# Moving one fill of a PSUM ring from the fourth step of a group to the third in a column-attention kernel

## The chip, the cores and the metric

The kernel runs on one core of one Trainium2 chip. The metric is the device time of one execution in microseconds (us); before the change it is 187.26 us, the median of three runs (186.82 to 187.31). The engines are named as the profile names them: PE is TensorE (PEld its weight loads), DVE is VectorE, ACT is ScalarE, POOL is GpSimd, SP is SyncE.

## What is computed

The input `x` is one array of 64 x 96 x 64 (s, r, c). It is normalised over 32 channel groups, and then an attention over s is made for each of the 96 columns r, with 8 heads of 32 channels. The result is added to `x`. Cut to what matters:

```python
x1 = layernorm(swapaxes(groupnorm(x), s, r), ln_g, ln_b)      # 96 x 64 x 64
gate = sigmoid(x1 @ wg + bg)
q, k, v = (x1 @ wq) / sqrt(32), x1 @ wk, x1 @ wv              # 8 heads of 32
aff = einsum('brshc,brthc->brhst', q, k) + 1e9 * (mask - 1)
w = softmax(aff, axis=-1)
out = (einsum('brhst,brthc->brshc', w, v) * gate) @ wo + bo
return x + swapaxes(out, r, s)
```

## The kernel before

**Tiles and groups.** The 96 columns are taken as 48 tiles of two columns (one in partitions 0 to 63, one in 64 to 127). Four tiles are a group (`TPG`), there are 12 groups, and two groups are one pass of the loop: the first pass and the last are written out, the ones between run in a hardware loop. The product of the weights of q and k is folded once into `wz`, so that a tile's scores are x times z with z = `wz` applied to x.

**The step of one tile.** On PE, step k of a pass issues, in this order: the scores S of tile k (line 844, four pairs of matmuls); the projection P of tile k-4 (line 767); the mix M of probabilities and v of tile k-2 (line 784); the turn back B of the mixed tile k-3 (line 793); the turn T of the shifted scores of tile k-1 (line 804); then the fills of that step. VectorE takes the row maximum of the scores (`row_max`), subtracts it (`shifts`), divides the mix (`att`), multiplies with the gate (`gated`), and after every second tile adds the two halves of the projection (`out_sum`, line 516). ScalarE takes the exponential of the turned scores (`probsT`, line 410) and copies what the fills have put in PSUM. S of the next tile waits for `shifts` of the one before; P of an even tile waits for `out_sum` of the pair before.

**The fills.** A group needs five products made in advance, one fill each: x (16 transposes of the normalised rows `xn_thrice`, line 722), z0 and z2 (two halves of z, line 701), v (32 matmuls, line 734) and gate (line 701). `fills_of` says in which step of a group each is issued: z0 in the first, z2 in the second, gate in the third, and in the fourth v of the next group and then x of the group after that.

**The ring.** Turns and fills share one ring of two halves of PSUM (`ring0`, `ring1`, two banks each). Each has an item number; even items use half 0, odd ones half 1. `FILLS` and `turn_item` give the numbers, nine per group; `AT_START` names those of the opening that stand apart, and `SKIPPED` the items that the last pass does not have. PE's wait ahead of an item is for `emptied` of the item before it on the same half, which ScalarE raises when it has copied it out; ScalarE waits for `filled`. ScalarE's queue has the same order as PE's fills: in each step first the exponential, then the copies of that step's fills. The copies of x (line 383) also wait for `scores_done` of the group's fourth tile, as they overwrite the x of that group.

**Where x comes from.** GpSimd normalises a group's rows two groups ahead, with sums by VectorE: `mean_sum` goes in the first step of a group, `variance_sum` in the second, and in the very first group one step later each (`late` = 1). Then GpSimd takes the power (line 304), writes `xn_thrice` (line 308) and its last column (line 311); the fill of x waits for that by `norm_step`.

**The tail.** After the last pass the four lagging stages of the last tiles are written out by hand in `tail`, beginning with T of tile 47. `keep_busy(free, n)` issues n matmuls of zeros of 512 columns into a bank nobody reads.

Of the kernel before, what the change touches and what calls it, by code (L numbers as in the profile page):

```python
# [41 lines left out]
TPG = 4  # L42
# [16 lines left out]
def msa_column_attention(nc, x, mask, ln_g, ln_b, wq, wk, wv, wg, bg, wo, bo, out):  # L59
# [3 lines left out]
    with ExitStack() as ctx:  # L63
        def sb(name, shape, dt=F32):
            return ctx.enter_context(nc.sbuf_tensor(name, shape, dt))

        def sem(name):
            return ctx.enter_context(nc.semaphore(name))
# [50 lines left out]
        gate = sb("gate", [P, GPI, 2 * TPG, 2, S])  # L119
# [13 lines left out]
        bank = [t[:, n, :] for t in (ring0, ring1, scores, work) for n in range(2)]  # L133
# [25 lines left out]
        emptied = [sem("emptied0"), sem("emptied1")]  # L159
# [10 lines left out]
        def positive(n):  # L170

            return not isinstance(n, int) or n > 0
# [6 lines left out]
        PRODUCT_BANKS = [bank[n] for n in (3, 4, 5, 6)]  # L179


        FILLS = {"x": 2, "z0": 4, "z2": 6, "v": 10, "gate": 17}
        AT_START = {("x", 0): 0, ("v", 0): 9, ("x", 1): 11}
        SKIPPED = [20, 22, 24, 28, 29]

        def fills_of(k, last):

            more = [[("z0", 1)], [("z2", 1)], [("gate", 0)], [("v", 1), ("x", 2)]][k % TPG]
            return [(u, k // TPG + n) for u, n in more
                    if not last or k // TPG + n < GPI]  # L190

        def place(item):

            return item % 2

        def through(it, item):

            skipped = len([m for m in SKIPPED if m < item and m % 2 == item % 2]) if isinstance(it, int) and it == ITERS - 1 else 0
            return 9 * it + item // 2 + 1 - skipped - (4 if item % 2 else 0)

        def fill_item(u, it, n):

            if isinstance(it, int) and (u, GPI * it + n) in AT_START:
                return AT_START[u, GPI * it + n] - 9 * GPI * it
            return 9 * n + FILLS[u]

        def turn_item(k):
            return 9 * (k // TPG) + 14 + 2 * (k % TPG) + k % TPG // 3

        def by_channel(row):  # L210
            return row.unsqueeze(1).broadcast_to([P, TPG, C])
# [128 lines left out]
        def _(act):  # L340
# [64 lines left out]
            def exponential(it, kn):  # L405
                n, item = TPI * it + kn, turn_item(kn)
                act.wait_ge(filled[place(item)], through(it, item))
                if positive(n - 1):
                    act.wait_ge(mixed, n - 1)
                nc.scalar.activation(probsT[:, kn % 2, :, :, :].rearrange("p r q s -> p r (q s)"),  # L410
                                     RING[place(item)][:, :, 0:2 * P], ACT.Exp).then_inc(emptied[place(item)], 1)

            def iteration(it, first, last):
                for k in range(TPI):
                    for kn in tiles_of(k, LAG_TURN, first):
                        exponential(it, kn)
                    if first and k == 0:
                        empty("v", 0, 0)
                        empty("x", 0, 1)
                        act.wait_ge(consts_kept, 2)  # L420
                    for u, n in fills_of(k, last):
                        empty(u, it, n)
# [8 lines left out]
        def _(dve):  # L431
# [106 lines left out]
            def iteration(it, first, last):  # L538
                for k in range(TPI):
# [11 lines left out]
                    if positive(j - 1):  # L551
                        two_ago = turn_item(k - 2)
                        dve.wait_ge(filled[place(two_ago)], through(it, two_ago))
# [75 lines left out]
        def _(pe):  # L629

            def keep_busy(free, n):

                for _ in range(n):
                    nc.tensor.matmul(free[:], filler[:, 0:P], filler[:], start=True, stop=True)  # L634
# [113 lines left out]
            def work_read(it, kn):  # L748

                n = TPI * it + kn  # L750
                pe.wait_ge(att_ready, n + 1)
                if positive(n):
                    pe.wait_ge(gated_ready, n)

            def project(it, kn):
                n, t = TPI * it + kn, kn % 2
                pe.wait_ge(gated_ready, n + 1)
                if isinstance(n, int) and n == 0:
                    pe.wait_ge(wo_here, 16 * 2)
                if t == 0 and positive(n):  # L760
                    pe.wait_ge(out_summed, TPI // 2 * it + kn // 2)
                pe.nop(nofuse=True)
                for h2 in range(2):
                    for part in range(2):
                        rows = slice(part * S, part * S + S)
                        for r in range(2):
                            done = nc.tensor.matmul(OUT[r * S:r * S + S, part, t * C:t * C + C],  # L767
                                                    gated[rows, kn % 2, r, h2, :],
                                                    wo_sb[rows, h2, :], start=(h2 == 0), stop=(h2 == 1))
                done.then_inc(projected, 1)  # L770

            def mix(it, kn, into):
                b, t, item = (kn // TPG) % 2, kn % TPG, turn_item(kn)
                pe.wait_ge(emptied[place(item)], through(it, item))
                if t == 0:
                    v_item = fill_item("v", it, kn // TPG)
                    if place(v_item) != place(item):
                        pe.wait_ge(emptied[place(v_item)], through(it, v_item))
                pe.nop(nofuse=True)
                for q in range(HP):  # L780
                    for h2 in range(2):
                        rows = slice(h2 * S, h2 * S + S)
                        for r in range(2):
                            done = nc.tensor.matmul(into[r * S:r * S + S, h2, q * VW:q * VW + VW],  # L784
                                                    probsT[rows, kn % 2, r, q, :],
                                                    v_sb[rows, b, r, t, q, :], start=True, stop=True)
                done.then_inc(mixed, 1)

            def turn_back(kn, into):
                for h2 in range(2):  # L790
                    for r in range(2):
                        rows = slice(r * S, r * S + S)
                        done = nc.tensor.transpose(into[:, r, h2 * S:h2 * S + S], att[rows, kn % 2, h2, :], ident[rows, rows])  # L793
                done.then_inc(att_turned, 1)

            def turn(it, kn):
                n, item = TPI * it + kn, turn_item(kn)
                pe.wait_ge(shifted, n + 1)
                pe.wait_ge(emptied[place(item)], through(it, item) - 1)
                pe.nop(nofuse=True)  # L800
                for q in range(HP):
                    for r in range(2):
                        rows = slice(r * S, r * S + S)
                        done = nc.tensor.transpose(RING[place(item)][:, r, q * S:q * S + S],  # L804
                                                   shifts[rows, kn % 2, q, :, :].rearrange("p h t -> p (h t)"),
                                                   ident[rows, rows])
                done.then_inc(filled[place(item)], 1)

            def tail():

                it = ITERS - 1
                turn(it, TPI - 1)
                work_read(it, TPI - 3)
                project(it, TPI - 4)
                mix(it, TPI - 2, MIX)
                turn_back(TPI - 3, BACK)
                mix(it, TPI - 1, LATE_MIX)
                keep_busy(bank[2], 1)
                work_read(it, TPI - 2)
                project(it, TPI - 3)  # L820
                turn_back(TPI - 2, BACK)
                pe.wait_ge(att_ready, PAIRS)
                turn_back(TPI - 1, LATE_BACK)
                project(it, TPI - 2)
                project(it, TPI - 1)

            def iteration(it, first, last):
                for k in range(TPI):
# [24 lines left out]
                    for kn in tiles_of(k, LAG_MIX, first):  # L853
                        mix(it, kn, MIX)
# [8 lines left out]
                    for u, n in fills_of(k, last):  # L863
                        fill(u, it, n)
# [6 lines left out]
            fill("z2", 0, 0)  # L871
            each_iteration(pe, iteration)
            tail()


# [21 lines left out]
```

## Time and profile before

| | |
|---|---|
| median of three runs | 187.26 us (186.82 to 187.31) |
| the profiled execution | 187.31 us |
| its span, first to last instruction | 185.5 us |
| PE, VectorE, ScalarE, GpSimd busy | 168.5, 130.2, 97.1, 82.2 us |
| mean granted clock of PE | 0.956 of full speed |

Busy times of matmuls are modelled at their ends and overlap a little, so PE's 168.5 us is not PE at its peak. The clock row of the page shows full speed but for a stretch from about 16 to 22 us, in the opening, and the last 9.5 us.

### The profile page before, as it was taken

To read this page: it belongs to the slowest core of one execution; us is meant where nothing else is said; L and a number is where in the kernel's file an instruction comes from. 1 tells how busy PE (TensorE), PEld (TensorE's weight loads), DVE (VectorE), ACT (ScalarE), POOL (GpSimd) and SP (SyncE) were. 2 spreads that over 40 slices of the span, in tenths; PEclk is the share of its full clock that TensorE was granted. 3 is DMA by queue.
4 is the path that set the end of the run, shared out by engine and by line. 5 is a ranking of instruction groups with operands and counts; after the bars stand their busy time and mean duration, and the time that the engine had idled before them with its cause. 6 is when DMAs were issued, how large, how long until landed. Compare 5 with 4: busy or idle time off the path is not lost.

```text
span 185.5 us, 9936 instructions
## 1 busy us (share of the span) xinstructions
PE 168.5 (91%) x4092; PEld 113.6 (61%) x4092; DVE 130.2 (70%) x349; ACT 97.1 (52%) x176; POOL 82.2 (44%) x117
## 2 busy tenths in 40 slices
PE   7898964999999999999999999999999999998781
PEld 2576332476685766674847667658476676665661
DVE  0465551669778769678798796877877958798551
ACT  0303224766666574755765757666657576642500
POOL 8411384284925635537448365383573620010100
PEclk9996599999999999999999999999999999999955
DMA  4930000000000010010010100100101001010011
GB/s 132 246 46 4 0 0 0 4 5 4 4 18 17 7 28 9 4 28 0 0 28 0 28 0 0 28 0 2 26 0 28 0 0 32 4 32 4 0 32 34
DMA packets 3942, 3.85 MB, mean 21 GB/s; under 512 B 1472, under 2 KB 3392, under 8 KB 3920
## 3 DMA queue, kind: packets, MB, share of 16 engines
q1 hardware_dynamic: 3248, 2.69, 6.4%
q10 hardware_dynamic: 640, 0.81, 1.9%
q8 instruction: 17, 0.28, 0.6%
q0 software_dynamic: 32, 0.03, 0.1%
q14 instruction: 5, 0.04, 0.1%
HBM read 1.96 MB, written 1.57 MB: 19 GB/s over the span
## 4 chain that ended last, share of the span: by engine, by line
PE 72%; DVE 9%; issue 7%; DMA 4%; POOL 2%; ACT 2%; ACTq 1%; DVEq 0%; POOLq 0%
PE ring L701 14%; PE scores L844 12%; PE work L784 10%; PE work L767 8%; PE ring L734 6%; PE work L793 6%; PE ring L804 5%; PE ring L722 5%; DMA x_sb<-in_x 4%; DVE att L493 2%; DVE out_sum L516 2%; PE ring L634 2%; DVE shifts L554 1%; PE ring L682 1%; DVE row_max L544 1%
## 5 line engine op out<-in xcount | busy, mean ns | idle before, releaser
L544 DVE TENSOR_REDUCE row_max<-scores 128x8 f32<-128x512 f32 x48 | 33.2, 692 | 31.6 <-PE scores L844 31.2
L410 ACT ACTIVATE probsT<-ring 128x512 f32<-128x512 f32 x48 | 28.6, 598 | 38.3 <-PE ring L804 38.3
L554 DVE TENSOR_TENSOR shifts<-scores,row_max 128x512 f32<-128x512 f32 x48 | 33.0, 687 | 1.7
L844 PE MATMUL scores<-z_sb,x_tz 64*64 64x256 f32 x192 | 31.1, 400 | 2.1 <-DVE z_sb L622 1.5
L784 PE MATMUL work<-v_sb,probsT 64*64 64x33 f32 x1504 | 31.2, 219 | 0.4 <-issue 0.3
L844 PE MATMUL scores<-z_sb,x_zt 64*64 64x256 f32 x192 | 31.1, 401 | 0.0
L388 ACT ACTIVATE z_sb<-ring 128x512 f32<-128x512 f32 x46 | 25.0, 595 | 8.9 <-PE ring L701 8.9
L767 PEld LDWEIGHTS work<-wo_sb,gated 64*64 64x64 f32 x768 | 19.3, 138 | 16.3 <-issue 13.7
L784 PEld LDWEIGHTS work<-v_sb,probsT 64*64 64x64 f32 x1504 | 28.0, 135 | 1.2 <-issue 1.0
L844 PEld LDWEIGHTS scores<-z_sb,x_tz 64*64 64x64 f32 x192 | 9.6, 131 | 29.7 <-issue 29.1
L701 PE MATMUL ring<-x_zt,wz 64*128 64x512 f32 x46 | 24.8, 619 | 1.8 <-ACT x_tz L383 1.5
L767 PE MATMUL work<-wo_sb,gated 64*64 64x64 f32 x768 | 21.7, 229 | 4.6 <-DVE out_sum L516 3.0
L286 POOL TENSOR_TENSOR x_sb<-x_sb,out_sum 128x256 f32 (+1 forms) x11 | 8.0, 732 | 39.3 <-DVE out_sum L516 39.3
L701 PE MATMUL ring<-x_tz,wz 64*128 64x512 f32 x46 | 25.0, 624 | 0.0
L804 PE MATMUL ring<-ident,shifts 64*128 64x64 f32 x384 | 19.8, 223 | 0.0
L493 DVE TENSOR_TENSOR att<-work,recip 128x256 f32<-128x256 f32 x47 | 19.6, 417 | 0.0
L304 POOL TENSOR_TENSOR ln_rstd<-ln_var,minus_half 128x4 f32<-128x4 f32 x11 | 11.2, 1014 | 15.6 <-DVE ln_var L477 14.9
L506 DVE SCALAR_TENSOR_TENSOR gated<-gate,work 128x256 f32<-128x256 f32 x47 | 17.8, 379 | 0.0
L401 ACT ACTIVATE gate<-ring,half_bg 128x512 f32<-128x512 f32 x24 | 15.2, 685 | 4.3 <-PE ring L701 4.3
L394 ACT ACTIVATE v_sb<-ring 128x512 f32<-128x512 f32 x24 | 13.0, 595 | 7.2 <-PE ring L734 7.2
L308 POOL TENSOR_TENSOR xn_thrice<-xn,ln_rstd 128x756 f32<-128x756 f32 x11 | 15.9, 1448 | 1.6 <-POOL ln_rstd L304 1.3
L300 POOL TENSOR_TENSOR xn<-xn,ln_neg 128x256 f32<-128x256 f32 x11 | 6.7, 613 | 21.4 <-DVE ln_neg L469 21.4
(122 smaller groups left out, 306.7 us busy)
## 6 DMA issues: line engine op xcount, KB each, us to landing
out_y<-x_sb SPq DMA_DIRECT2D x22, 64.0 KB, 2.0
x_sb<-in_x ACTq DMA_DIRECT2D x2, 256.0 KB, 4.7
x_sb<-in_x SPq DMA_DIRECT2D x2, 256.0 KB, 5.8
x_sb<-in_x SPq DMA_DIRECT2D x2, 128.0 KB, 6.4
x_sb<-in_x ACTq DMA_DIRECT2D x2, 128.0 KB, 7.0
out_y<-x_sb SPq DMA_DIRECT2D x4, 32.0 KB, 2.2
wqk_in<-in_L_conv_wq SPq DMA_DIRECT2D x1, 64.0 KB, 7.1
wqk_in<-in_L_conv_wk SPq DMA_DIRECT2D x1, 64.0 KB, 7.0
```

Source lines behind the costliest of these rows:

```text
L308: nc.gpsimd.tensor_tensor(xn_thrice[:, :, :, 0:LAST], xn[:, :, 0:LAST].unsqueeze(2).broadcast_to([P, TPG, 3, LAST]), ln_rstd[:].unsqueeze( ...
L388: copied = nc.scalar.activation(z_sb[:, b, int(u[1]) + row, :], src[:, row, :], ACT.Copy)
L410: nc.scalar.activation(probsT[:, kn % 2, :, :, :].rearrange("p r q s -> p r (q s)"), RING[place(item)][:, :, 0:2 * P], ACT.Exp).then_inc(e ...
L493: nc.vector.tensor_tensor(att[:, kn % 2, :, :].rearrange("p h (q a) -> p h q a", a=A), by_head[:, :, :, 0:A], recip[:, kn % 2, :, :].unsqu ...
L506: nc.vector.scalar_tensor_tensor(out=gated[:, kn % 2, :, :, :].rearrange("p r h s -> p r (h s)"), in0=gate[:, b, :, :, :].rearrange("p (r ...
L544: nc.vector.reduce_max(maxima, by_head, axis=AXIS.X).then_inc(max_ready, 1)
L554: nc.vector.tensor_tensor(shifts[:, k % 2, :, :, :].rearrange("p q h t -> p h q t"), by_head, maxima.unsqueeze(3).broadcast_to([P, 2, HP, S]),
L701: done = nc.tensor.matmul(into[:, row, :], weights(rows, row), kept[rows, n % 2, :], start=True, stop=True)
L767: done = nc.tensor.matmul(OUT[r * S:r * S + S, part, t * C:t * C + C], gated[rows, kn % 2, r, h2, :], wo_sb[rows, h2, :], start=(h2 == 0), ...
L784: done = nc.tensor.matmul(into[r * S:r * S + S, h2, q * VW:q * VW + VW], probsT[rows, kn % 2, r, q, :], v_sb[rows, b, r, t, q, :], start=T ...
L804: done = nc.tensor.transpose(RING[place(item)][:, r, q * S:q * S + S], shifts[rows, kn % 2, q, :, :].rearrange("p h t -> p (h t)"), ident[ ...
L844: done = nc.tensor.matmul(scores[r * S:r * S + S, h2, 0:HP * S].rearrange("p (q t) -> p q t", q=HP), X_TOK[h2][rows, b, c:c + S], z_sb[row ...
```

## The change

The fill of x moves from the fourth step of a group, where it stood behind v, to the third, where it stands behind gate. The item numbers follow: x, which had 9n + 2 for its group n, gets 9n + 0, v gets 9n + 11 instead of 9n + 10, and the turn of a group's third tile has the number after it, so that within the loop the halves still alternate. The list of skipped items follows too. The mix of a group's first tile waits for v's copy in every case, as the two are now on different halves. And `tail` gets three matmuls of zeros behind the turn of tile 47.

```diff
-        FILLS = {"x": 2, "z0": 4, "z2": 6, "v": 10, "gate": 17}
-        AT_START = {("x", 0): 0, ("v", 0): 9, ("x", 1): 11}
-        SKIPPED = [20, 22, 24, 28, 29]
+        FILLS = {"x": 0, "z0": 4, "z2": 6, "v": 11, "gate": 17}
+        AT_START = {("v", 0): 9, ("x", 1): 11}
+        SKIPPED = [18, 22, 24, 27, 29]
...
-            more = [[("z0", 1)], [("z2", 1)], [("gate", 0)], [("v", 1), ("x", 2)]][k % TPG]
+            more = [[("z0", 1)], [("z2", 1)], [("gate", 0), ("x", 2)], [("v", 1)]][k % TPG]
...
         def turn_item(k):
-            return 9 * (k // TPG) + 14 + 2 * (k % TPG) + k % TPG // 3
+            return 9 * (k // TPG) + 14 + 2 * (k % TPG) + k % TPG // 2
...
                     v_item = fill_item("v", it, kn // TPG)
-                    if place(v_item) != place(item):
-                        pe.wait_ge(emptied[place(v_item)], through(it, v_item))
+                    pe.wait_ge(emptied[place(v_item)], through(it, v_item))
...
                 it = ITERS - 1
                 turn(it, TPI - 1)
+                keep_busy(bank[2], 3)
                 work_read(it, TPI - 3)
```

On PE, in the first group of the first pass, the x of group 2 stood between the last matmuls of v and the scores of tile 4:

```order
L734 MATMUL ring<-wv_sb,x_tz 64x128 x2
L734 MATMUL ring<-wv_sb,x_zt 64x128 x2
L722 MATMUL ring<-ident,xn_thrice 128x64 [waits emptied0,norm_step]
L722 MATMUL ring<-ident,xn_thrice 128x64 x15
L844 MATMUL scores<-z_sb,x_tz 64x256 [waits emptied1,shifted]
L844 MATMUL scores<-z_sb,x_tz 64x256
```

After the change it stands between gate (`wg_sb`) and the scores of tile 3, with the same waits, and v follows in the next step:

```order
L701 MATMUL ring<-x_zt,wg_sb 128x512 [waits emptied1]
L701 MATMUL ring<-x_tz,wg_sb 128x512
L722 MATMUL ring<-ident,xn_thrice 128x64 [waits emptied0,norm_step]
L722 MATMUL ring<-ident,xn_thrice 128x64 x15
L844 MATMUL scores<-z_sb,x_tz 64x256 [waits shifted]
L844 MATMUL scores<-z_sb,x_tz 64x256
```

So x is ahead of one more tile's scores, mix, turn back and turn than it was.

On ScalarE, in the same group, the two copies of x move ahead of one exponential (`probsT`) and the copies of v:

```order
 L410 ACTIVATE probsT<-ring 128x512
 L401 ACTIVATE gate<-ring,half_bg 128x8x64 x2
+L383 ACTIVATE x_zt<-ring 128x512
+L383 ACTIVATE x_tz<-ring 128x512
 L410 ACTIVATE probsT<-ring 128x512
 L394 ACTIVATE v_sb<-ring 128x16x32 x2
-L383 ACTIVATE x_zt<-ring 128x512
-L383 ACTIVATE x_tz<-ring 128x512
 L410 ACTIVATE probsT<-ring 128x512
```

What moved is the pair of x copies alone; what was ahead of them now queues behind them.

On PE in the tail, the turns of tiles 46 and 47 and the projection of tile 44 stood like this:

```order
L804 MATMUL ring<-ident,shifts 128x64 [waits shifted,emptied1]
L804 MATMUL ring<-ident,shifts 128x64 x7
L804 MATMUL ring<-ident,shifts 128x64 [waits shifted,emptied0]
L804 MATMUL ring<-ident,shifts 128x64 x7
L767 MATMUL work<-wo_sb,gated 64x64 [waits out_summed,gated_ready,att_ready]
```

Now both turns are on ring half 0, and the three matmuls of zeros stand behind them:

```order
L803 MATMUL ring<-ident,shifts 128x64 [waits shifted,emptied0]
L803 MATMUL ring<-ident,shifts 128x64 x7
L803 MATMUL ring<-ident,shifts 128x64 [waits shifted,emptied0]
L803 MATMUL ring<-ident,shifts 128x64 x7
L634 MATMUL ring<-filler 128x512 x3
L767 MATMUL work<-wo_sb,gated 64x64 [waits out_summed,gated_ready,att_ready]
```

The first turn's wait changed from half 1 to half 0, so the second one waits for the half that the first has just filled.

## Rows read from the trace of the kernel before

**Rows 1.** The page, busy shares and costliest groups (busy us, mean ns).

```profile
PE 168.5 (91%) x4092; PEld 113.6 (61%) x4092; DVE 130.2 (70%) x349; ACT 97.1 (52%) x176; POOL 82.2 (44%) x117
...
L410 ACT ACTIVATE probsT<-ring 128x512 f32<-128x512 f32 x48 | 28.6, 598 | 38.3 <-PE ring L804 38.3
```

**Rows 2.** The waits view: who waited for whom, us, times, longest.

```profile
DVE row_max L544 <- PE scores L844: 31.2, 37, 4.5
...
PE work L767 <- DVE out_sum L516: 3.0, 8, 1.0
...
PE ring L701 <- ACT x_tz L383: 1.5, 2, 1.3
```

**Rows 3.** Timeline of PE, first group (start us, duration us).

```profile
37.43 0.43 PE L844 MATMUL scores<-z_sb,x_tz 64*64 64x256 f32 x2
...
40.23 0.71 PE L722 MATMUL ring<-ident,xn_thrice 64*128 64x64 f32 x16
40.87 0.43 PE L844 MATMUL scores<-z_sb,x_tz 64*64 64x256 f32 x2
```

**Rows 4.** Timeline of GpSimd: last column of `xn_thrice`, groups 2 and 3.

```profile
39.92 0.20 POOL L311 COPY xn_thrice<-bias_tok 128x8 f32<-128x8 f32 x1
...
48.69 0.20 POOL L311 COPY xn_thrice<-bias_tok 128x8 f32<-128x8 f32 x1
```

**Rows 5.** Timeline of VectorE, fifth step (idle before it and its releaser in brackets).

```profile
42.45 0.42 DVE L465 TENSOR_REDUCE ln_sum<-xn 128x4 f32<-128x256 f32 x1 [0.16 <-POOL xn L295]
```

**Rows 6.** Timeline of PE, fourth step of the second group: S, P, M, v.

```profile
49.71 0.43 PE L844 MATMUL scores<-z_sb,x_tz 64*64 64x256 f32 x2
...
50.19 0.41 PE L767 MATMUL work<-wo_sb,gated 64*64 64x64 f32 x16
50.42 0.62 PE L784 MATMUL work<-v_sb,probsT 64*64 64x33 f32 x32
...
51.49 0.33 PE L734 MATMUL ring<-wv_sb,x_tz 64*64 64x128 f32 x2
```

**Rows 7.** Timeline of ScalarE, same step: copies of gate and of x.

```profile
49.83 1.27 ACT L401 ACTIVATE gate<-ring,half_bg 128x512 f32<-128x512 f32 x2 [0.33 <-PE ring L701]
...
53.64 0.60 ACT L383 ACTIVATE x_zt<-ring 128x512 f32<-128x512 f32 x1
54.12 0.62 ACT L383 ACTIVATE x_tz<-ring 128x512 f32<-128x512 f32 x1
```

**Rows 8.** The chain that ended last: fillers in the opening, a copy, its matmuls.

```profile
10.58 1.51 PE work L634 x7
...
32.53 1.09 ACT z_sb L388 x2
33.76 1.13 PE ring L701 x4
```

**Rows 9.** Timeline of VectorE, fourth step of the second group.

```profile
50.44 0.69 DVE L544 TENSOR_REDUCE row_max<-scores 128x8 f32<-128x512 f32 x1 [0.85 <-PE scores L844]
```

**Rows 10.** Timeline of PE, third step of the third group: S and P.

```profile
58.84 0.43 PE L844 MATMUL scores<-z_sb,x_tz 64*64 64x256 f32 x2
...
59.70 0.46 PE L767 MATMUL work<-wo_sb,gated 64*64 64x64 f32 x16 [0.20 <-DVE out_sum L516]
```

**Rows 11.** Timeline of PE, the tail: turns, projection, last mix, last projections.

```profile
173.56 0.70 PE L804 MATMUL ring<-ident,shifts 64*128 64x64 f32 x16
175.31 0.46 PE L767 MATMUL work<-wo_sb,gated 64*64 64x64 f32 x16 [1.05 <-DVE out_sum L516]
...
176.80 1.08 PE L784 MATMUL scores<-v_sb,probsT 64*64 64x33 f32 x32
...
180.42 1.13 PE L767 MATMUL work<-wo_sb,gated 64*64 64x64 f32 x32 [0.73 <-DVE gated L506]
```

**Rows 12.** Windows: length, busy us of PE, PEld, DVE, ACT, POOL, clock, DMA.

```profile
25.80:29.20 3.40, 1.54 (x40) 1.26 (x40) 1.94 (x3) 1.08 (x2) 3.24 (x5) 1.00 0.00 0
...
176.00:185.50 9.50, 4.82 (x114) 3.67 (x107) 3.15 (x10) 0.00 (x0) 0.45 (x1) 0.50 0.13 32
```

## The prediction

> **What bounds the kernel now.** I read four views. The page's busy shares say that PE (TensorE) is busy 91% of the span [rows 1], so what moves PE's stream moves the end. The waits view says who is late: VectorE waits for PE's scores 37 times, 31.2 us in all, while PE waits for VectorE's `out_sum` 3.0 us in all and for the copied x only twice, 1.5 us, both in the opening [rows 2]. So nowhere in the loop does the product z0 wait for the x that feeds it; an earlier x repays nothing there. Third, PE's timeline, step by step, where a step is one tile: scores S, projection P, mix M, turn back B, turn T, then the fills of that step. Measured from S, P starts at +0.48, M at +0.71, the v fill at +1.78 [rows 6], without a gap. Last, PE, ScalarE and the clock at the end of the program.
>
> One wait does recur. In a group's third step P waits for `out_sum` of the second: S at 58.84, P at 59.70, that is +0.86 instead of +0.48 [rows 10, 6], 0.38 us per group. VectorE's second step carries the extra sum of squares. It starts at its scores, so the wait hangs on that step alone. The change leaves it.
>
> **Part 1, the first group: x must be ready a step earlier, and is not.** PE reaches the new place of x for group 2 where it now starts S of tile 3, at 37.43 [rows 3]. The fill waits for GpSimd's last piece of `xn_thrice`, which ends at 39.92 + 0.20 = 40.12 [rows 4]. The statistics behind it are taken in VectorE's second and third steps of this group (`late` = 1), which the diff leaves alone, so 40.12 stays. That these GpSimd times are true is borne out by VectorE: its `ln_sum` at 42.45 waits 0.16 us for the next pieces of the same chain [rows 5]. Before, x came behind the v matmuls and started at 40.23, just after the data [rows 3]: the wait was hidden under scores 3 and v. Now nothing hides it, since scores 3 stands behind x in PE's order. So x starts at 40.23 again, S of tile 3 at 40.87 instead of 37.43. From S of tile 3 to S of tile 4 took 40.87 - 37.43 = 3.44 with x, whose own part is 40.87 - 40.23 = 0.64; without it 2.80. The v wait of part 2 adds 0.17 here, so S of tile 4 comes at 43.84, 2.97 late. VectorE's 0.16 us wait for GpSimd goes, as GpSimd is not later: **+2.8** (2.6 to 3.0).
>
> **Part 2, groups 1 to 9: v now waits for the copies of x.** The 16 transposes of x cost the same 0.64 in the third step as in the fourth. Moved too is ScalarE's pair of copies. They must wait for the scores of the fourth step (`scores_done`), and v, two ring items later, needs the same ring half, so it waits until x is copied out. Take the trace's tile 7, S at 49.71. ScalarE's gate copies start at 49.83 and last 1.27 [rows 7], so end at 51.10; with x in between the new S comes at 49.71 + 0.64 = 50.35 and the gate copies end at new S + 0.75. The scores are done at S + 0.73 (row_max at 50.44 [rows 9]). The copies of x take 53.64 to 54.12 + 0.62, 1.10 us [rows 7]: they end near S + 1.89. From a copy's end to the matmul it frees: 33.76 - (32.53 + 1.09) = 0.14 [rows 8]. v can start at S + 2.03, and wants S + 1.78: 0.25 us. In group 0 gate is long copied, the scores decide, and the wait is the 0.17 used above. Queued behind the waiting v on PE are the next scores, and VectorE waits for those; nothing in the next steps takes the delay back, since they start from S. Nine groups: 9 x 0.25 = **+2.25**. Bounds: 0, if some of this handover is shorter than the modelled ends say, and 9 x 0.35 = 3.1, if the exponential, queued behind x on ScalarE, slips too. A gain here needs the rival below.
>
> GpSimd's data come in time here: for group 3 they ended at 48.69 + 0.20 = 48.89 [rows 4], and the new x would start where tile 7's S stood, at 49.71 [rows 6], 0.8 us later. The added wait in `mix` asks for a v that was copied a group ago: 0.
>
> **Part 3, the tail.** Two things. First, `turn_item` and the skipped items now put the turns of both last tiles on ring half 0; before, tile 46 had half 1. Back to back they started at 173.56 and took 0.70 [rows 11]. Now the last turn waits until ScalarE has read the one before: T ends near 173.97, the exponential takes 0.60 [rows 1], the handover 0.14 [rows 8], so T starts at about 174.75 and ends at 175.16. Three fillers of 1.51/7 = 0.22 us each [rows 8] end at 175.81, and P of tile 44, which started at 175.31 after a gap of 1.05 [rows 11], is pushed by 0.5: the gap no longer covers turn and fillers. Second, the clock. From 176.0 on PE was granted 0.50, its 1.2 GHz level [rows 12], after that gap; the fillers are there to fill it. At 2.4 GHz the mix of tile 47 takes 0.62 instead of 1.08, the last two projections 2 x 0.23 (50.42 - 50.19) instead of 1.13 [rows 6, 11]; that is 1.1, and about 0.5 more for the mix, the projection and the turns between them: 1.6 if the clock holds to the end. The most it could be is half of the 4.82 us that PE was busy there, 2.4 [rows 12]; the least 0. I take that it holds, as PE's work between the gaps grows by 0.65 us: 0.5 - 1.6 = **-1.1** (-1.9 to +0.5).
>
> **Sum**, against the profiled execution, 187.31 us with what lies around its span of 185.5: 187.31 + 2.8 + 2.25 - 1.1 = 191.26. The median before is 187.26, 0.05 lower: 191.2.
>
> **The rivals.**
> (a) The clock falls anyway in the tail: the turn and the fillers cost 0.5 and nothing comes back. 187.31 + 2.8 + 2.25 + 0.5 = 192.9. For it: the wait for the exponential opens a gap of its own. Against it: more dense work than before.
> (b) v does not wait in the loop, the handover being shorter: 187.31 + 2.8 - 1.1 = 189.0.
> (c) The stall of group 0 is hidden, if GpSimd's chain really ends some 2.7 us sooner: 187.31 + 2.25 - 1.1 = 188.5. Against it the 0.16 us wait [rows 5].
> (d) The other side, faster: VectorE, not PE, sets the pace of a group. Then the extra 0.64 us in the third step lets VectorE catch up, the v wait costs nothing, and the 0.38 us before P goes in nine groups, 3.4 us: 187.31 + 2.8 - 1.1 - 3.4 = 185.6. It decides from the point where VectorE carries its lag from one step into the next. Against it: VectorE waited for the scores in 37 of 48 steps [rows 2], so it enters most steps with nothing left over.
> (e) The stall of 2.8 us in group 0 brings the clock down there. The low stretch of the tail made 4.82 us of PE's work out of some 2.4 [rows 12]; that again here gives 191.26 + 2.4 = 193.7. Against it: from 25.8 to 29.2 PE was busy 1.54 of 3.40 us and the clock stayed 1.00 [rows 12]. The Trainium skill, "TensorE: Matmul & The Clock Gate", section "Why this matters for your kernels", says that pauses between matmul bursts in mid-kernel make the clock drop; by that rule (e) would be the result. This trace does not agree at gaps of about 1.3 us, and shows none of 2.8.
>
> **How the numbers follow.** Forecast 0.50, (a) 0.20, (b) 0.10, (c) 0.07, (d) 0.08, (e) 0.05. About 0.3%, 0.56 us, is what a measurement of this kernel can tell from no change. Faster by more than that is (d), 0.08. Within it are the low edges of (b) and (c), where the tail also gives its most: 0.07. Slower: 0.85. The range runs from the forecast's low end with (b) and (c), 188.4, to (a) with part 2 near its upper bound, 193.2; it leaves out (d), (e) and some edges.
>
> **What would show it.** In the changed kernel's PE timeline a gap of about 2.8 us ahead of the first x in the loop, ending at 40.2; S of tile 4 near 43.7. In later groups the v fill at S + 2.0, behind ScalarE's x copies. In the tail a turn, an exponential, a turn, three fillers, and a granted clock of 1.00 beyond 181 us. Wrong it would be if x of group 2 started before 39 us, if v kept its +1.78, or if P of the third steps came at +0.48.

## The result, and the profile after

The changed kernel takes 195.29 us (median of four runs, 194.09 to 196.26) against 187.28 us: a ratio of 1.0373, with a 95% interval of 1.0322 to 1.0424. Over all its 23 executions on record the median is 194.46. Ratios here and below are taken over the faster executions alone, those within 1.5% of the fastest of their kernel, so they can differ from the quotient of the medians beside them. The forecast was 191.2, the range ended at 193.2. The profiled execution took 193.29 us with a span of 191.5, 6.0 more than the span before; it is the third lowest of the 23.

The page of the changed kernel, the busy row and the row of PE's clock in 40 slices (tenths of full speed):

```profile
PE 170.4 (89%) x4095; PEld 115.4 (60%) x4095; DVE 129.8 (68%) x349; ACT 98.0 (51%) x176; POOL 82.0 (43%) x117
...
PEclk9996699966999999999999999999999999999995
```

The first row answers to [rows 1]. The second has a second dip, in the two slices from about 38 to 48 us, that the kernel before did not show there.

PE's timeline around the first x in the loop, which answers to [rows 3]:

```profile
36.67 0.59 PE L701 MATMUL ring<-x_tz,wg_sb 64*128 64x512 f32 x1
40.18 1.12 PE L722 MATMUL ring<-ident,xn_thrice 64*128 64x64 f32 x16 [2.93 <-POOL xn_thrice L311]
41.23 0.69 PE L844 MATMUL scores<-z_sb,x_tz 64*64 64x256 f32 x2
...
42.13 1.02 PE L783 MATMUL work<-v_sb,probsT 64*64 64x33 f32 x32
...
45.68 0.60 PE L844 MATMUL scores<-z_sb,x_tz 64*64 64x256 f32 x2
```

PE waits 2.93 us for GpSimd's `xn_thrice`, as forecast. But the transposes of x then take 1.12 instead of 0.71, and a mix 1.02 instead of 0.62: PE now runs at its lower clock. S of tile 4 comes at 45.68, not at 43.7.

Windows of the same trace (length, busy us of PE, PEld, DVE, ACT, POOL, granted clock, DMA):

```profile
37.00:39.00 2.00, 0.26 (x2) 0.00 (x0) 0.86 (x4) 1.26 (x2) 1.51 (x2) 1.00 0.01 4
39.00:40.00 1.00, 0.00 (x0) 0.00 (x0) 0.00 (x0) 0.00 (x0) 1.00 (x2) 0.64 0.00 0
40.00:46.00 6.00, 5.82 (x104) 5.12 (x108) 2.12 (x5) 1.71 (x4) 2.21 (x4) 0.50 0.01 3
46.00:47.00 1.00, 1.00 (x56) 0.82 (x48) 0.42 (x1) 1.00 (x2) 0.00 (x0) 0.94 0.00 0
47.00:186.00 139.00, 132.78 (x3656) 91.71 (x3649) 108.15 (x285) 82.96 (x146) 60.26 (x81) 1.00 0.05 12
186.00:191.50 5.50, 1.13 (x32) 0.97 (x32) 1.28 (x5) 0.00 (x0) 0.45 (x1) 0.51 0.12 28
```

The clock falls in the slice from 39 to 40, in the middle of the stall, stays at 0.50 (1.2 GHz) until 46, and then holds to 186.

S of tiles 16 and 40 in the kernel before, which bound six quiet groups, and then in the changed kernel, both from PE's timeline:

```profile
78.64 0.43 PE L844 MATMUL scores<-z_sb,x_tz 64*64 64x256 f32 x2 [0.23 <-issue]
...
152.24 0.43 PE L844 MATMUL scores<-z_sb,x_tz 64*64 64x256 f32 x2
```

```profile
83.57 0.43 PE L844 MATMUL scores<-z_sb,x_tz 64*64 64x256 f32 x2
...
158.30 0.41 PE L844 MATMUL scores<-z_sb,x_tz 64*64 64x256 f32 x2
```

That is (152.24 - 78.64) / 6 = 12.27 us a group before and (158.30 - 83.57) / 6 = 12.46 after. With S of tile 4 at 40.87 [rows 3] and 45.68, the 6.0 us of the span come together so: +4.81 up to tile 4, +0.12 from there to tile 16 (83.57 - 78.64 = 4.93), +1.13 from 16 to 40 (158.30 - 152.24 = 6.06), and nothing more behind it. (The +0.12 is smaller than what this stretch varies by from trace to trace; see part 2 below.) The prediction had 2.8, 2.25 for the whole loop, and -1.1 for the tail.

One group of the loop, PE's timeline of tiles 22 and 23 (third and fourth step) in the changed kernel; it answers to [rows 6, 10]:

```profile
101.55 0.43 PE L844 MATMUL scores<-z_sb,x_tz 64*64 64x256 f32 x2
...
102.48 0.46 PE L767 MATMUL work<-wo_sb,gated 64*64 64x64 f32 x16 [0.27 <-DVE out_sum L516]
...
103.49 0.41 PE L803 MATMUL ring<-ident,shifts 64*128 64x64 f32 x8
103.74 0.65 PE L701 MATMUL ring<-x_zt,wg_sb 64*128 64x512 f32 x1
...
104.88 0.71 PE L722 MATMUL ring<-ident,xn_thrice 64*128 64x64 f32 x16
105.52 0.43 PE L844 MATMUL scores<-z_sb,x_tz 64*64 64x256 f32 x2
...
107.48 0.33 PE L734 MATMUL ring<-wv_sb,x_tz 64*64 64x128 f32 x2
```

v starts at S + 1.96 (107.48 - 105.52); it was S + 1.78. The forecast was 2.03. P of the third step still waits for `out_sum`, at S + 0.93.

ScalarE's timeline in the same place, which answers to [rows 7]:

```profile
104.95 1.27 ACT L401 ACTIVATE gate<-ring,half_bg 128x512 f32<-128x512 f32 x2 [0.33 <-PE ring L701]
106.25 0.60 ACT L383 ACTIVATE x_zt<-ring 128x512 f32<-128x512 f32 x1
106.74 0.59 ACT L383 ACTIVATE x_tz<-ring 128x512 f32<-128x512 f32 x1
```

The copies of x follow those of gate at once and end at 106.74 + 0.59 = 107.33; v starts 0.15 later.

### The profile page after: what moved, and what is told of

It is laid out like the page before. It is cut to its first block, busy times and chain, and to the rows that moved or that the text cites. A ratio compares the mean times of both kernels' runs of the same rounds, so it can differ in the third digit from the quotient of the medians.

```text
span 191.5 us, 9938 instructions
## 1 busy us (share of the span) xinstructions
PE 170.4 (89%) x4095; PEld 115.4 (60%) x4095; DVE 129.8 (68%) x349; ACT 98.0 (51%) x176; POOL 82.0 (43%) x117
## 3 DMA queue, kind: packets, MB, share of 16 engines
HBM read 1.96 MB, written 1.57 MB: 18 GB/s over the span
## 4 chain that ended last, share of the span: by engine, by line
PE 67%; DVE 10%; issue 9%; POOL 4%; DMA 4%; ACT 2%; ACTq 1%; DVEq 1%; POOLq 0%
PE ring L701 12%; PE scores L844 11%; PE work L783 9%; PE work L767 7%; PE ring L734 7%; PE work L792 5%; PE ring L803 5%; PE ring L722 4%; DMA x_sb<-in_x 4%; DVE att L493 2%; DVE shifts L554 2%; DVE out_sum L516 2%; PE ring L634 2%; POOL xn_thrice L308 2%; DVE row_max L544 1%
## 5 line engine op out<-in xcount | busy, mean ns | idle before, releaser
L844 PE MATMUL scores<-z_sb,x_tz 64*64 64x256 f32 x192 | 31.6, 404 | 1.6 <-DVE z_sb L622 1.5
L844 PEld LDWEIGHTS scores<-z_sb,x_tz 64*64 64x64 f32 x192 | 10.4, 135 | 21.9 <-issue 20.8
L803 PE MATMUL ring<-ident,shifts 64*128 64x64 f32 x384 | 20.5, 226 | 0.7 <-issue 0.7
L803 PEld LDWEIGHTS ring<-ident,shifts 64*128 64x128 f32 x384 | 16.3, 141 | 1.4 <-issue 1.2
```

Source lines behind the costliest of these rows:

```text
L844: done = nc.tensor.matmul(scores[r * S:r * S + S, h2, 0:HP * S].rearrange("p (q t) -> p q t", q=HP), X_TOK[h2][rows, b, c:c + S], z_sb[row ...
```

## The experiments

Each table row below is a median against the kernel before on the same chip; the kernel before there took 188.3 to 188.5 us. Over its 29 runs the time went from 185.56 to 190.38, and time and mean granted clock ran against each other (correlation -0.78, worked out from the runs). Two medians of four executions of the changed kernel, 195.29 and 194.14, differ by 1.15 us, twice what the prediction took for the noise. So a median of four is good to about a microsecond, and a trace is compared by stretches.

| kernel | us | before there | ratio, 95% interval |
|---|---|---|---|
| changed kernel again | 194.14 | 188.41 | 1.0327, 1.0250 to 1.0403 |
| + early statistics | 190.06 | 188.41 | 1.0095, 1.0047 to 1.0144 |
| + matmuls of zeros in the stall | 191.83 | 188.41 | 1.0200, 1.0139 to 1.0260 |
| - its three in the tail | 195.10 | 188.41 | 1.0361, 1.0285 to 1.0436 |
| before + early statistics | 187.41 | 188.33 | 0.9942, 0.9893 to 0.9990 |
| before + three in the tail | 188.67 | 188.33 | 1.0009, 0.9959 to 1.0059 |
| changed, last turn on the other half | 195.06 | 188.33 | 1.0368, 1.0289 to 1.0447 |
| changed, third copy of x | 197.63 | 188.33 | 1.0486, 1.0402 to 1.0569 |
| before + early statistics + warm opening | 187.42 | 188.47 | 0.9969, 0.9916 to 1.0023 |
| changed + the same two | 189.25 | 188.47 | 1.0069, 1.0028 to 1.0110 |
| before + early statistics, again | 187.89 | 188.47 | 0.9857, 0.9799 to 0.9915 |

**The changed kernel again**, without an edit.

> The changed kernel again, unaltered, for a second trace of it. Its first trace gave 193.29 us, its runs up to 196.3. Theory A: the spread comes from TensorE's clock, which falls in the stall ahead of the first x in the loop and comes back after a stretch that differs from run to run. Then this trace shows the same stall up to 40.2 us, S of tile 40 a further 6 to 9 us behind the kernel before, and a difference in time from 193.29 that is found in the stretches at clock 0.50. Theory B: the spread is spread over the loop (ring waits of differing length). Then the group lengths from tile 16 to 40 differ from 12.46 us by 0.2 us or more, at clock 1.00.

Its trace stalls again, for 2.95 us. Windows of that trace:

```profile
32.00:33.00 1.00, 1.00 (x4) 0.00 (x0) 0.00 (x0) 0.00 (x0) 0.00 (x0) 0.53 0.00 0
33.00:35.00 2.00, 2.00 (x20) 0.97 (x20) 0.53 (x1) 1.09 (x2) 0.00 (x0) 0.50 0.00 0
35.00:36.00 1.00, 1.00 (x6) 0.26 (x4) 1.00 (x3) 0.60 (x1) 0.00 (x0) 0.77 0.00 0
36.00:42.00 6.00, 3.04 (x67) 1.94 (x67) 2.48 (x8) 2.95 (x5) 4.33 (x6) 1.00 0.02 4
42.00:43.00 1.00, 1.00 (x18) 0.72 (x18) 0.00 (x0) 0.00 (x0) 0.89 (x2) 0.65 0.00 0
43.00:45.00 2.00, 2.00 (x52) 1.71 (x48) 1.57 (x4) 1.09 (x2) 0.72 (x1) 0.50 0.00 0
```

The clock falls behind the stall in this execution too, here only after x, and comes back sooner. In this one it also fell at 32 us, behind the idle gaps of the opening, where the kernel is unchanged. The loop from tile 16 to 40 takes 12.46 us a group again, so theory A holds there: these two executions differ in their low stretches and not in those groups. S of tile 2, ahead of everything that was changed, stands at 36.23 instead of 34.82, and S of tile 5 comes 12.61 us behind it instead of 13.72 (48.84 - 36.23, 48.54 - 34.82). Another 0.4 us lies in the last pass, from S of tile 40 to S of tile 47 (19.79 instead of 19.38).

**Early statistics for group 2**: VectorE's idle time behind its first step is used.

> The changed kernel with one more edit: VectorE takes the sums of group 2 at the end of the first step instead of in the second and third, so that its normalised rows are written some 4.5 us earlier (near 35.5 instead of 40.1) and x of group 2 need not wait. Theory A (the stall of group 0 and the clock it brings down make most of the loss): S of tile 4 comes back to about 41, the clock holds, and the time falls by 4.8 us or more, to 188 to 189, with a spread as small as that of the kernel before. Rival (the loss sits in the loop's later groups): the stall goes but no more than 2 to 3 us are won, 191 or above.

```diff
+                    if first and k == 0:
+                        mean_sum(2)
+                        mean(2)
+                        variance_sum(2)
+                        variance(2)
```

(The four calls are taken out of the second and third steps of the first group.) GpSimd's `xn_thrice` is complete at 35.57 instead of 40.1, and PE goes from gate to x without a wait:

```profile
37.90 0.59 PE L706 MATMUL ring<-x_tz,wg_sb 64*128 64x512 f32 x1
38.29 0.70 PE L727 MATMUL ring<-ident,xn_thrice 64*128 64x64 f32 x16
38.92 0.43 PE L849 MATMUL scores<-z_sb,x_tz 64*64 64x256 f32 x2
...
40.94 0.33 PE L739 MATMUL ring<-wv_sb,x_tz 64*64 64x128 f32 x2 [0.40 <-ACT x_tz L383]
```

The time falls by 4.1 us, to 190.06, where 4.8 or more was expected. This trace has the low stretch at 32 us, which puts its S of tile 4 at 41.84; whether that also made the median was not tried. The spread, 188.5 to 192.1, is not smaller than that of the kernel before. The stall with its clock is the larger part of the loss. The last row also shows part 2 of the prediction: v waits for the copy of x, by the profile's own word.

**Matmuls of zeros in the stall.** The data come as late as before, but PE is not idle.

> The changed kernel with twelve matmuls of zeros ahead of the first x in the loop, into the bank that x then fills: the wait for the data stays, the idle of TensorE goes. If the clock is what makes the second part of the loss, S of tile 3 stays near 40.9, the clock stays at 1.00 from 38 to 46 us, S of tile 4 comes near 43.8 (instead of 45.7), and the time falls by about 2 us, to 191.3 in a quiet run. If the clock has no part, the time stays at 193.3 or above.

```diff
                 if u == "x":
+                    if isinstance(it, int) and it == 0 and n == 2:
+                        keep_busy(bank[0], 12)
                     pe.wait_ge(norm_step, NORM_STEPS * (GPI * it + n) + 7)
```

PE's timeline and then the windows of that trace:

```profile
37.06 2.76 PE L634 MATMUL ring<-filler 128*128 128x512 bf16 x12
40.11 0.71 PE L724 MATMUL ring<-ident,xn_thrice 64*128 64x64 f32 x16 [0.28 <-POOL xn_thrice L311]
40.75 0.43 PE L846 MATMUL scores<-z_sb,x_tz 64*64 64x256 f32 x2
...
43.66 0.41 PE L846 MATMUL scores<-z_sb,x_tz 64*64 64x256 f32 x2
```

```profile
39.00:40.00 1.00, 0.83 (x4) 0.20 (x2) 0.00 (x0) 0.00 (x0) 1.00 (x3) 1.00 0.00 0
40.00:46.00 6.00, 5.49 (x172) 4.65 (x172) 3.76 (x10) 3.12 (x6) 2.10 (x3) 1.00 0.01 3
```

The clock stays at 1.00, and S of tile 4 stands at 43.66: 2.79 us behind the kernel before, where the prediction's part 1 had 43.84. Against the changed kernel's 45.68 that leaves 2.02 us for the clock; in the medians it is 194.14 - 191.83 = 2.3. This parts the two.

The clock's part is not the same in each execution. From S of tile 2 to S of tile 5, which leaves out most of the opening, it goes like this in the kernel before and then in this one:

```profile
34.86 0.43 PE L844 MATMUL scores<-z_sb,x_tz 64*64 64x256 f32 x2
...
43.63 0.43 PE L844 MATMUL scores<-z_sb,x_tz 64*64 64x256 f32 x2
```

```profile
34.70 0.43 PE L846 MATMUL scores<-z_sb,x_tz 64*64 64x256 f32 x2
...
46.34 0.43 PE L846 MATMUL scores<-z_sb,x_tz 64*64 64x256 f32 x2
```

That is 8.77 us before and 11.64 here: 2.87 for the stall alone. With the early statistics of the run above, without a stall, it is 8.51. The five traces that have the stall and no zeros in it (the two of the changed kernel, and those without the three in the tail, with the last turn moved and with the third copy) take 13.72, 12.61, 14.19, 14.18 and 14.18. So the clock adds 1.0 to 2.5 us there, 2.1 in the profiled execution and 2.5 in three of the five.

**The three matmuls of zeros in the tail**, taken out of the changed kernel, and put into the kernel before (there into a scores bank).

> The changed kernel without its three matmuls of zeros in the tail. By the prediction's part 3 they cost 0 to 0.5 us in front of the projection of tile 44 and give back 1.6 by holding the clock: without them the projection starts earlier by up to 0.5, the clock falls to 0.50 near the end, and the time rises by about 1 us. Rival: the clock's fall in the tail hangs on the place of the tail in time, not on the fillers; then the time changes by less than 0.5 us or falls.

> The kernel before with three matmuls of zeros behind the last turn (into a scores bank), and nothing else of the change. By part 3 of the prediction they fit into the 1.05 us gap, hold the clock and give back up to 1.6 us. By the traces of the changed kernel, whose tail at clock 1.00 up to 186 us was only 0.7 to 1.1 us shorter from the projection of tile 44 on, I expect 0.3 to 1.0 us less than the kernel before. Rival: the place of the clock's fall is not theirs to move: within 0.3 us.

```diff
-                keep_busy(bank[2], 3)
```

Without them the changed kernel took 195.10 against 194.14. That is the rise of 1 us that was expected, but two medians of this kernel differ by as much, and the trace does not put it in the tail: from S of tile 47 to the end of the span it took 14.06 us without them (193.4 - 179.34), 13.82 and 13.92 with them. Its clock held at 1.00 to 188.0 without the fillers, 8.7 us past its last S at 179.34. In the kernel before they changed nothing: 188.67 against 188.33, and 13.8 us for that stretch with them, 14.0 without. Such differences are within what traces of one tail differ by (13.4 to 14.0 in four with the tail of the kernel before). So no gain from them is shown, in the time or in the traces.

Whether they hold the clock is open. It fell 8.0 to 10.6 us behind S of tile 47 in the eight traces with them, and 4.5, 5.6, 8.3, 8.4 and 9.3 us behind it in the five without. What is shown is that little hangs on it: in the two traces where it fell soonest the last pair of projections started 8.92 us behind that S, in the other eleven 8.28 to 8.90.

**The last turn back on the other half of the ring.**

> The changed kernel with the turn of tile 47 back on the other ring half than that of tile 46 (item 29 instead of 30), the three matmuls of zeros moved to a scores bank. If the shared half costs what part 3 said, the turn starts 0.8 us earlier, the fillers end before the projection's data are there, and the projection of tile 44 starts 0.1 to 0.6 us earlier; 0.1 to 0.6 us less in all. Rival: the wait for out_sum ends last anyway; nothing changes.

```diff
-        SKIPPED = [18, 22, 24, 27, 29]
+        SKIPPED = [18, 22, 24, 27]
...
+            if k == TPI - 1 and isinstance(it, int) and it == ITERS - 1:
+                return 29
```

PE's tail in the changed kernel's second trace (tile 47's S at 178.48), and then with the edit (S at 178.79):

```profile
181.23 0.46 PE L803 MATMUL ring<-ident,shifts 64*128 64x64 f32 x8 [0.74 <-ACT probsT L410]
181.62 0.82 PE L634 MATMUL ring<-filler 128*128 128x512 bf16 x3
182.37 0.46 PE L767 MATMUL work<-wo_sb,gated 64*64 64x64 f32 x16
```

```profile
181.09 0.46 PE L805 MATMUL ring<-ident,shifts 64*128 64x64 f32 x8 [0.29 <-DVE shifts L556]
181.48 0.82 PE L636 MATMUL scores<-filler 128*128 128x512 bf16 x3
182.26 0.46 PE L769 MATMUL work<-wo_sb,gated 64*64 64x64 f32 x16
```

On the shared half the turn waits 0.74 us for the exponential, and P starts at S + 3.89; on the other half at S + 3.47. The mechanism of part 3 is there, 0.42 us in this pair of traces. The others agree: P starts at S + 3.46 to 3.81 in the five traces with the tail order of the kernel before, and at S + 3.89 to 4.43 in the seven with a shared half. In the time it did not come out: 195.06, where the changed kernel had 194.14 in another batch.

**A third copy out of the ring behind the copies of x**, in groups 3 to 11, so that the half comes free later.

> The changed kernel with a third copy out of the ring, to a spare tile, behind ScalarE's two copies of x in groups 3 to 11, so that the ring half comes free 0.5 us later. If v waits for these copies, as part 2 says, v starts at S + 2.45 instead of S + 1.96 in the fourth steps, and nine groups lose 0.5 us each, 4 to 4.5 us in all. If the loop's loss is elsewhere (in out_sum, in the exponential ahead of x), v stays at S + 1.96 and the time grows by less than 1 us.

```diff
+                    if not (isinstance(it, int) and g < 3):
+                        copied = nc.scalar.activation(spare[:].rearrange("p (r c) -> p r c", r=2),
+                                                      src[:, :, 2 * P:4 * P], ACT.Copy)
```

PE's timeline of a fourth step (S and v):

```profile
108.00 0.43 PE L848 MATMUL scores<-z_sb,x_tz 64*64 64x256 f32 x2
...
110.45 0.33 PE L738 MATMUL ring<-wv_sb,x_tz 64*64 64x128 f32 x2 [0.59 <-ACT spare L387]
```

v at S + 2.45, as expected, and the profile names the copy. The kernel takes 197.63, 3.5 more than the changed kernel and less than the 4 to 4.5 expected, and a group from tile 16 to 40 takes 12.80, 0.34 more and not the 0.49 by which v was put off. The rest comes back one step later: in the changed kernel P of the next first step waits for `out_sum` at S + 0.70 in every second group, here it stands at S + 0.43. A wait behind the first one was covered by it.

**The early statistics in the kernel before**, and the opening kept warm by matmuls of zeros in its idle gaps.

> The kernel before with the early statistics of group 2 alone (the edit that brought the changed kernel from 194.1 to 190.1). There x of group 2 stood behind v, at 40.23, with its data at 40.12, so no wait of TensorE is to be taken away: the time stays within 0.5 us of the kernel before on the same chip. If the early statistics were a gain of their own, apart from the stall, it would fall by 1 us or more, and the 4.1 us won with the changed kernel would not all be the stall's.

> The kernel before with the early statistics of group 2 and three bursts of five matmuls of zeros in the opening's idle gaps (ahead of the first scores, ahead of and behind the x of group 1). The kernel before spreads over 187.0 to 191.0 us on this chip. If its spread comes from a clock that in some runs falls about 32 us, after those gaps, the clock now holds from 23 us on in the trace and the runs stay within about 1 us, near 186.5 to 187.5. If the spread has another cause, the runs still cover 3 us.

```diff
             fill("z2", 0, 0)
+            keep_busy(bank[6], 5)
...
                         fill("v", 0, 0)
+                        keep_busy(bank[7], 5)
                         fill("x", 0, 1)
+                        keep_busy(bank[7], 5)
```

> The changed kernel with the same two edits, so that neither the stall of group 0 nor the clock is left in it; what remains against the kernel before with the same edits is the loop and the tail. By the traces (12.46 against 12.27 us a group from tile 16 to 40) the loop alone makes 9 x 0.2 = 1.7 us, so 1.3 to 2.5 us above that kernel. If the loop's loss were the prediction's 2.25, or the tail cost 0.5 on top, it would be 2.3 to 3.

> The kernel before with the early statistics alone, in more rounds, since it came out 0.6% below the kernel before. If that is a gain (VectorE's second and third steps are 0.6 us shorter each in the first group, S of tile 4 at 40.26 instead of 40.87), it is 0.4 to 1 us below again; if it was the clock's luck, within 0.3 us.

The early statistics look like a small gain of their own, which I had not expected: the medians, 187.41 and 187.89, lie 0.9 and 0.6 us under those of the kernel before. The second is 0.997 of 188.47, so the 0.9857 of the table should not be read as its size. In the traces S of tile 4 comes at 40.26 and 40.32 instead of 40.87; 0.4 us of that lies behind S of tile 0 (13.97 and 13.98 instead of 14.37), the rest in the opening. So of the 4.1 us that they won in the changed kernel 0.4 to 0.9 are not the stall's.

The clock of the warm opening was 1.00 from 23 us on in its trace, as expected, but so it was in the traces of the early statistics alone, and the runs still covered 185.26 to 189.25. So the zeros do not keep every execution warm, or the spread has other parts. The traces show two, without their cause. The opening up to S of tile 2 took 34.60 to 37.74 us over 13 traces; where the clock fell at 32 to 34 us, in three of them, that made 1.0 of it. And TensorE has idle times of 0.2 to 0.8 us that the profile lays to no engine ("issue"), at places that differ from trace to trace.

With both edits in both kernels, 189.25 against 187.42: 1.8 us are left for the loop and the tail, within the 1.3 to 2.5 that the traces gave. The lowest medians are those of the kernel before with the early statistics, with and without the warm opening; the changed kernel does not pass the kernel before in any form tried.

## Why the prediction was wrong

**What bounds the kernel**: held up to the tail. PE's order decides there, and what was lost in the stall was not made up later. In the tail VectorE's steps end last (part 3).

**Part 1, the stall**: its place, its cause and its size were right: with the clock held, S of tile 4 stood at 43.66 for 43.84. The step that failed is that the clock would stay up through it. The sum has no term for the clock behind the stall, and rival (e), that the stall brings it down, got 0.05. The runs show 2.0 us there in the profiled execution and 1.0 to 2.5 over five traces, gone with matmuls of zeros in the stall. I had argued from a stretch with PE busy 1.54 of 3.40 us at clock 1.00 [rows 12]. There PE's work came between gaps of about 1.3 us; in the stall it did nothing for 2.9. The price put on (e), 2.4, was near what was measured. That its time, 193.7, is near the profiled 193.29 is partly luck: it carries +2.25 for the loop and -1.1 for the tail, both wrong, and their sum, 1.15, is near the 1.25 and 0 that came. The Trainium skill, "TensorE: Matmul & The Clock Gate", section "Why this matters for your kernels", says that pauses between matmul bursts in mid-kernel make the clock drop. This trace agrees: 0.64 in the slice from 39 to 40 us, after an idle stretch from 37.3. I should have given the rule more weight than a row of another kind of gap.

**Part 2, the loop**: the mechanism was right, the size too large. v waits for the copies of x, by the doubled copy and by the profile's own word, at S + 1.96 for S + 2.03. Of the 0.25 us a group, 0.04 is a slip: the terms as given, 0.75 + 1.10 + 0.14, add up to S + 1.99 and not to 2.03. Measured, the wait is 0.18 and the group 0.19 longer from tile 16 to 40.

Between tiles 4 and 40 this trace lost 1.25 in all against 2.25, but the groups before tile 16 can't be sized by it. From S of tile 4 to S of tile 16 five traces with the loop of the kernel before took 37.40 to 38.87 us and seven with the changed loop 37.41 to 38.41; from tile 16 to 40 they took 73.59 to 73.67 and 74.65 to 75.06, so the loss is clear there, 1.0 to 1.5 us.

The move itself costs next to nothing, as part 2 had it: from tile 16 to 40 the four steps of a group took 2.83, 2.77, 3.15 and 3.52 us before and 2.91, 2.73, 3.93 and 2.89 after, +0.78 in the third and -0.63 in the fourth, with the wait of 0.18 in it. What failed besides the size is that nothing in the next steps would take a delay back. P of the next first step waits for `out_sum` in every second group, at S + 0.70 instead of S + 0.48. Of the 0.49 us by which the third copy put v off, 0.15 came back, mostly at that P.

**Part 3, the tail**: its first half was right in kind: the last turn waits for the exponential, 0.42 us in the trace. Its second half failed: -1.1 was put on the tail, and it came to -0.1 or -0.2 in the trace. The clock did hold to 186, 8.4 us behind S of tile 47, and it held about as long in three of the five traces without the fillers. What it gave back was small. From the start of P of tile 44 to the start of the last pair of projections it was 186.53 - 182.11 = 4.42 us, against 180.42 - 175.31 = 5.11 before [rows 11]: 0.7, not 1.6. P of tile 44 itself had come 0.6 later, so counted from S of tile 47 the last pair starts at 8.85 (186.53 - 177.68) against 8.92 (180.42 - 171.50). The last pair took 1.13 in both.

PE's tail in the changed kernel:

```profile
182.11 0.46 PE L767 MATMUL work<-wo_sb,gated 64*64 64x64 f32 x16
...
183.22 0.67 PE L783 MATMUL scores<-v_sb,probsT 64*64 64x33 f32 x32
...
184.40 0.92 PE L767 MATMUL work<-wo_sb,gated 64*64 64x64 f32 x16 [0.19 <-DVE att L493]
...
186.53 1.13 PE L767 MATMUL work<-wo_sb,gated 64*64 64x64 f32 x32 [0.82 <-DVE gated L506]
```

The mix is down to 0.67 from 1.08, but the projections wait for VectorE (`att`, `gated`), 0.82 us ahead of the last pair against 0.73 before, and VectorE's `att` and `gated` take the same 0.40 to 0.42 us each in both tails. I had taken the sum of PE's own savings as if PE alone made the path.

**Sum**: with +2.0 for the clock, 1.25 instead of 2.25 and nothing for the tail, 187.31 + 2.8 + 2.0 + 1.25 = 193.36, the profiled 193.29. The median of the first four lies 2.0 higher still, that of all 23 executions 1.2 higher. The clock behind the stall, 0.5 us more in three of five traces, is one part of that, and low stretches at other places, as in the second trace, can be another; what made the median of the first batch was not tried.

**Rivals**: (b), (c) and (d) fell: v waits, the stall was there, and P of the third steps kept its wait. Of (a), neither the clock's early fall nor the loss of 0.5 us came; it was right only in that next to nothing was won in the tail.

## What to carry to other kernels

A fill moved earlier is paid for where its data are made: look for a place, here the first group, where the producer runs later than in the loop, and move the producer first. A wait on an otherwise dense TensorE can cost itself and then the clock: 2.9 us of idle here drew another 1.0 to 2.5 behind it, so price both, and try matmuls of zeros to part them. In a ring of two halves a moved item can become a new wait for whoever comes two items later, and part of a small delay there may be covered by the next wait, so add up single waits with care.

## What was not expected of the hardware

The clock fell in the middle of a stall of 2.93 us in one trace, and only after a stall of 2.93 to 2.95 in the four others that had one; from the windows, the low stretch lasted 6.8 us in the first and 3.4 in the second trace of the changed kernel. The low stretches of an unchanged opening moved from trace to trace in the same way, one of them, at 32 to 34 us, appearing in three traces of 13. Over 29 runs of the kernel before, time and clock ran against each other over a spread of 4.8 us.
